# Opening stages of a deformable-attention layer: depthwise taps split between VectorE and TensorE, other engines and buffers for transposes and sampling

## The diff under test

Twenty of the 36 taps become matmuls: ScalarE fills DG with 20 diagonal matrices of tap weights, and TensorE sums the products of these with strided views of QP in PSUM. VectorE keeps 16 taps and adds the two sums. ScalarE, not VectorE, copies the pixel transposes out of PSUM: four tiles ahead of Sign and Ln, twelve behind. The sampling weights have two buffers on either side of the transpose, the transposes of image i+1 are issued ahead of the sampling of image i, and only the two diagonal blocks are computed, by two matmuls of 64 output partitions and 64 columns. The stores of the features start part by part, and keys and values come behind the first group of the bias network's first layer. GpSimd's first feature maps also wait until all pixels are transposed.

```diff
+PE_TAPS = 20
+        DG = at(40976, PE_TAPS * P).rearrange("p (n m) -> p n m", n=PE_TAPS)
-        WS = at(11520, 1024)
-        WST = at(12544, 1024).rearrange("p (k j) -> p k j", k=QT)
+        WS = [late[:, a:a + 1024] for a in (3328, 4352)]
+        WST = [at(a, 1024).rearrange("p (k j) -> p k j", k=QT) for a in (10240, 12544)]
...
# sync
-            sp.wait_ge(s_fs_done, 1)
-            for r in range(6):
-                sp.dma_start(FD[r].rearrange("i j x -> j i x"), FS[:, r, :, :]).then_inc(s_f_stored, 16)
+            for part in range(3):
+                sp.wait_ge(s_fs_done, part + 1)
+                for r in (part, 3 + part):
+                    sp.dma_start(FD[r].rearrange("i j x -> j i x"), FS[:, r, :, :]).then_inc(s_f_stored, 16)
# gpsimd
+            pool.wait_ge(s_xt_mm, TILES)
             pool.wait_ge(f_in, LOADS)
             spread(0)
# scalar
+            act.wait_ge(s_cw_in, 64)
+            for n in range(PE_TAPS):
+                tap = TAPS * TAPS - PE_TAPS + n
+                ins = nc.scalar.activation(DG[:, n, :], ident[:, :], ACT.Copy, scale=v("dw")[:, tap:tap + 1])
+            ins.then_inc(s_dg_done, 1)
...
+            def pixels_first(m):
+                act.wait_ge(s_xt_mm, m + 1)
+                nc.scalar.copy(XT[:, m // QT, m % QT, :], ps[:, 4 + m % 4, :]).then_inc(s_xt_out, 1)
+
+            for m in range(4):
+                pixels_first(m)
             act.wait_ge(s_diff_done, 1)
             nc.scalar.activation(D3, D2, ACT.Sign).then_inc(s_sign_done, 1)
             act.wait_ge(s_diff_done, 2)
             nc.scalar.activation(D4, D4, ACT.Ln).then_inc(s_ln_done, 1)
+            for m in range(4, TILES):
+                pixels_first(m)
+
+            def sampled(i):
+                act.wait_ge(s_kv_mm, i + 1)
+                nc.scalar.copy(KVS[:, i, :], ps[:, 4 + i % 2, 0:J]).then_inc(s_kv_out, 1)
 
             for i in imgs:
                 act.wait_ge(s_wst_mm, i + 1)
+                b0 = 2 * (i % 2)
+                nc.scalar.copy(WST[i % 2], ps[:, b0:b0 + 2, :].rearrange("p a (k j) -> p (a k) j", j=P)).then_inc(s_wst_out, 1)
                 if i:
-                    act.wait_ge(s_kv_mm, i)
-                b0 = 2 * (i % 2)
-                nc.scalar.copy(WST, ps[:, b0:b0 + 2, :].rearrange("p a (k j) -> p (a k) j", j=P)).then_inc(s_wst_out, 1)
-                act.wait_ge(s_kv_mm, i + 1)
-                for g in range(2):
-                    h = slice(GD * g, GD * g + GD)
-                    nc.scalar.copy(KVS[h, i, :], ps[h, 4 + i % 2, h]).then_inc(s_kv_out, 1)
...
             first_high(0, 0)
+            keys_and_values()
             first_high(0, 1)
# vector
-            for tap in range(TAPS * TAPS):
+            for tap in range(TAPS * TAPS - PE_TAPS):
...
+            dve.wait_ge(s_tap_mm, 1)
+            inside = CACC.rearrange("p (i j) -> p i j", i=IMG)[:, :, 0:J]
+            nc.vector.tensor_tensor(inside, ps[:, 1, :].rearrange("p (i j) -> p i j", i=IMG), inside, ALU.add).then_inc(s_acc_done, 1)
-            for m in range(TILES):
-                dve.wait_ge(s_xt_mm, m + 1)
-                nc.vector.tensor_copy(XT[:, m // QT, m % QT, :], ps[:, 4 + m % 4, :]).then_inc(s_xt_out, 1)
...
             for i in imgs:
-                if i:
-                    dve.wait_ge(s_wst_mm, i)
-                nc.vector.tensor_tensor(WS.rearrange("p (y x) -> p y x", x=SIDE),
+                if i >= 2:
+                    dve.wait_ge(s_wst_mm, i - 1)
+                nc.vector.tensor_tensor(WS[i % 2].rearrange("p (y x) -> p y x", x=SIDE),
# tensor
+            pe.wait_ge(s_q_out, CC * NBLK)
+            pe.wait_ge(s_dg_done, 1)
+            for n in range(PE_TAPS):
+                y, x = divmod(TAPS * TAPS - PE_TAPS + n, TAPS)
+                ins = mm(ps[:, 1, :], DG[:, n, :], QP[:, :, y:y + 29:STRIDE, x:x + 29:STRIDE], start=(n == 0), stop=(n == PE_TAPS - 1))
+            ins.then_inc(s_tap_mm, 1)
...
                 for k in range(QT):
-                    ins = mm(ps[:, 4 + i % 2, 0:P], XT[:, b, k, c * P:(c + 1) * P], WST[:, k, :], start=(k == 0), stop=(k == QT - 1))
+                    for g in range(2):
+                        ins = mm(ps[GD * g:GD * g + GD, 4 + i % 2, 0:J], XT[:, b, k, c * P + GD * g:c * P + GD * g + GD],
+                                 WST[i % 2][:, k, J * g:J * g + J], start=(k == 0), stop=(k == QT - 1))
                 ins.then_inc(s_kv_mm, 1)
 
+            turn_weights(0)
             for i in imgs:
-                for g in range(2):
-                    h = slice(GD * g, GD * g + GD)
-                    ins = mm(ps[h, 7, i * J:(i + 1) * J], KVS[h, i, :], QKVW[h, 2, i // 2, :], start=True, stop=True)
-            ins.then_inc(s_vproj, 1)
-            pe.wait_ge(s_kv_ready, 4)
+                if i + 1 < IMG:
+                    turn_weights(i + 1)
+                sample(i)
...
             first_layer(0, 0)
+            keys_and_values()
             for n in range(2):
+                if n:
+                    pe.wait_ge(s_kv_ready, 4)
```

More of the change, by code:

```diff
@@ L228, in build @@
         FM = at(14080, PIX, BF16).rearrange("p (u y x) -> p u y x", u=2, y=SIDE)
-        FS = at(10752, 768, BF16).rearrange("p (r i f) -> p r i f", r=6, i=IMG)
+        FS = late[:, 2560:3328].bitcast(BF16).rearrange("p (r i f) -> p r i f", r=6, i=IMG)
         H2 = [at(a, 2048).rearrange("p (i f) -> p i f", i=4) for a in (40976, 8192)]
@@ L232, in build @@
         GEL = at(38416, 512).rearrange("p (i j) -> p i j", i=IMG)
[L233 to L237, removed]
-        WS = at(11520, 1024)
-        WST = at(12544, 1024).rearrange("p (k j) -> p k j", k=QT)
+        DG = at(40976, PE_TAPS * P).rearrange("p (n m) -> p n m", n=PE_TAPS)
+        D1, D2, D3, D4 = (late[:, a:a + 512] for a in range(0, 2048, 512))
+        WXYF = late[:, 2048:2560]
+        WXY = WXYF.rearrange("p (i a x) -> p i a x", i=IMG, a=2)
+        WS = [late[:, a:a + 1024] for a in (3328, 4352)]
+        WST = [at(a, 1024).rearrange("p (k j) -> p k j", k=QT) for a in (10240, 12544)]
         PSB = at(43024, 512)
@@ L359, in build @@
         s_xt_out = sem("xt_out")
+        s_dg_done = sem("dg_done")
+        s_tap_mm = sem("tap_mm")
         s_acc_done = sem("acc_done")
@@ L732, in _, with keys_and_values @@
             nc.scalar.activation(D4, D4, ACT.Ln).then_inc(s_ln_done, 1)
+            for m in range(4, TILES):
[3 more added lines that the diff above has]
+                nc.scalar.copy(KVS[:, i, :], ps[:, 4 + i % 2, 0:J]).then_inc(s_kv_out, 1)
             for i in imgs:
                 act.wait_ge(s_wst_mm, i + 1)
+                b0 = 2 * (i % 2)
+                nc.scalar.copy(WST[i % 2], ps[:, b0:b0 + 2, :].rearrange("p a (k j) -> p (a k) j", j=P)).then_inc(s_wst_out, 1)
                 if i:
-                    act.wait_ge(s_kv_mm, i)
-                b0 = 2 * (i % 2)
-                nc.scalar.copy(WST, ps[:, b0:b0 + 2, :].rearrange("p a (k j) -> p (a k) j", j=P)).then_inc(s_wst_out, 1)
-                act.wait_ge(s_kv_mm, i + 1)
+                    sampled(i - 1)
+            sampled(IMG - 1)
+            def keys_and_values():
+                act.wait_ge(s_bd_zero, 5)
+                act.wait_ge(s_kproj, 1)
+                act.wait_ge(s_vproj, 1)
                 for g in range(2):
                     h = slice(GD * g, GD * g + GD)
-                    nc.scalar.copy(KVS[h, i, :], ps[h, 4 + i % 2, h]).then_inc(s_kv_out, 1)
-            act.wait_ge(s_bd_zero, 5)
-            act.wait_ge(s_kproj, 1)
-            act.wait_ge(s_vproj, 1)
-            for g in range(2):
-                h = slice(GD * g, GD * g + GD)
-                nc.scalar.activation(KBD[h, :, h], ps[h, 6, :].rearrange("p (i j) -> p i j", i=IMG), ACT.Copy,
-                                     scale=SCALE).then_inc(s_kv_ready, 1)
-                nc.scalar.copy(VBD[h, :, h], ps[h, 7, :].rearrange("p (i j) -> p i j", i=IMG)).then_inc(s_kv_ready, 1)
+                    nc.scalar.activation(KBD[h, :, h], ps[h, 6, :].rearrange("p (i j) -> p i j", i=IMG), ACT.Copy,
+                                         scale=SCALE).then_inc(s_kv_ready, 1)
+                    nc.scalar.copy(VBD[h, :, h], ps[h, 7, :].rearrange("p (i j) -> p i j", i=IMG)).then_inc(s_kv_ready, 1)
             def first_high(it, g):
@@ L1085, in _ @@
             dve.wait_ge(s_q_out, CC * NBLK)
-            for tap in range(TAPS * TAPS):
+            acc = CACC.rearrange("p (r c) -> p r c", c=KV)
+            for tap in range(TAPS * TAPS - PE_TAPS):
                 y, x = divmod(tap, TAPS)
@@ L1089, in _ @@
                 rows = qp_flat[:, first:first + 72 * 136].rearrange("p (r c) -> p r c", c=136)[:, :, 0:32:4]
-                acc = CACC.rearrange("p (r c) -> p r c", c=KV)
                 wt = v("dw")[:, tap:tap + 1]
@@ L1093, in _ @@
                     step(nc.vector.tensor_scalar(acc, rows, wt, None, ALU.mult))
-                elif tap < TAPS * TAPS - 1:
+                else:
```

(53 more changed lines are left out.)

## What the kernel has to compute

```python
x = batchnorm(x)                                   # 2 images, 512 channels, 32 x 32
q = grouped_conv1x1(x, q_w)                        # 8 groups of 64 channels
off = conv(q.reshape(B * G, 64, H, W), off_dw_w,   # depthwise, 6 x 6 taps, stride 4, padding 1
           stride=4, groups=64)                    # -> 8 x 8 positions
off = tanh(einsum(gelu(off + off_dw_b), off_pw_w)) * 4.0
vgrid = grid(8, 8) + off                           # 64 sampled positions for each image and group
kv = grid_sample_bilinear(x.reshape(B * G, 64, H, W), vgrid_scaled)
k, v = grouped_conv1x1(kv, k_w), grouped_conv1x1(kv, v_w)
pos = grid_q[None, :, None, :] - vgrid_scaled[:, None, :, :]
bias = sign(pos) * log(abs(pos) + 1)               # the features
bias = relu(bias @ cpb_w0 + cpb_b0)                # 128 hidden units, for 16 * 1024 * 64 positions
bias = relu(bias @ cpb_w1 + cpb_b1) @ cpb_w2 + cpb_b2
attn = softmax(q * SCALE @ k.T + bias)
```

## Where the time went without the edit

| | before |
|---|---|
| time, median of 3 runs | 4982.69 us (4980.72 to 4986.48) |
| time of the profiled execution | 4977.72 us |
| its span on the core | 4975.9 us |
| PE, DVE, ACT, POOL busy | 4263.3, 3605.8, 2698.0, 791.8 us |
| first query matmul starts | 15.8 us |
| first sampling-weight matrix starts (L1141) | 105.23 us |
| first map of position features starts on POOL (L659) | 118.6 us |
| first hidden activation of the bias network starts (L758) | 147.41 us |

### Its profile

The page is one execution under the profiler, slowest core; times in us unless marked ns, Lnnn a source line. Parts: engine busy times, 40 slices in busy tenths (PEclk is TensorE's granted clock), DMA queues, the critical chain, the costliest instruction groups (busy, mean ns, idle before and its releaser), DMA issues.

```text
span 4975.9 us, 69730 instructions
## 1 busy us (share of the span) xinstructions
PE 4263.3 (86%) x22656; PEld 2580.9 (52%) x22656; DVE 3605.8 (72%) x7728; ACT 2698.0 (54%) x3576; POOL 791.8 (16%) x381
## 2 busy tenths in 40 slices
PE   3899999999999999999769995789874777877773
PEld 2555555555555555555328873445432555655653
DVE  7688888888888888888533222334355999999997
ACT  1677777777777777777421122234321556555564
POOL 1122222222222222222020000000010212221122
PEclk7999999999999999999879996899987777787786
DMA  1000000000000000000120000000000000000000
GB/s 43 2 3 2 3 2 3 2 3 2 3 2 3 3 2 3 2 3 2 35 76 1 1 9 0 17 14 13 22 38 20 3 4 4 4 2 4 4 4 5
DMA packets 39950, 45.63 MB, mean 9 GB/s; under 512 B 20152, under 2 KB 29371, under 8 KB 38591
## 3 DMA queue, kind: packets, MB, share of 16 engines
q1 hardware_dynamic: 39152, 43.90, 2.9%
q10 hardware_dynamic: 720, 0.68, 0.0%
HBM read 35.76 MB, written 8.80 MB: 9 GB/s over the span
## 4 chain that ended last, share of the span: by engine, by line
PE 65%; issue 23%; DVE 5%; POOL 3%; ACT 3%; DMA 1%; DVEq 0%; ACTq 0%; SPq 0%; POOLq 0%
PE psum L1644 12%; PE psum L1655 10%; PE psum L1646 10%; PE psum L1645 9%; PE psum L1810 3%; PE psum L1630 3%; POOL late L700 3%; PE psum L1731 2%; PE psum L1730 2%; PE psum L1732 2%; PE psum L1843 2%; PE psum L1787 1%; PE psum L1724 1%; PE psum L1857 1%; DVE arena L1095 1%
## 5 line engine op out<-in xcount | busy, mean ns | idle before, releaser
L1150 DVE SCALAR_TENSOR_TENSOR h_parts<-psum,h_parts 128x1024 fp32r<-128x1024 f32 x1024 | 1206.4, 1220 | 345.5 <-ACT h_parts L758 345.5
L758 ACT ACTIVATE h_parts<-psum 128x1024 fp32r<-128x1024 f32 x1024 | 994.9, 1024 | 554.7 <-PE psum L1630 554.7
L1644 PE MATMUL psum<-h_parts,w_parts 128*128 128x512 f32 x2044 | 900.3, 440 | 2.5 <-DVE h_parts L1150 2.5
L1646 PE MATMUL psum<-h_parts,w_parts 128*128 128x512 f32 x2044 | 807.8, 395 | 0.0
L1645 PE MATMUL psum<-h_parts,w_parts 128*128 128x512 f32 x2044 | 800.1, 391 | 0.0
L659 POOL TENSOR_TENSOR arena<-arena 128x1024 bf16<-128x1024 bf16 x256 | 487.9, 1906 | 1872.6 <-PE psum L1630 1206.2
L1157 DVE TENSOR_SCALAR arena<-psum,vec 128x512 f32<-128x512 f32 x1024 | 740.5, 751 | 2.7 <-PE psum L1646 1.2
L764 ACT ACTIVATE arena<-psum,vec 128x512 f32<-128x512 f32 x1024 | 699.8, 692 | 5.8 <-PE psum L1646 2.7
L1644 PEld LDWEIGHTS psum<-h_parts,w_parts 128*128 128x128 f32 x2044 | 382.0, 187 | 612.0 <-issue 450.7
L1655 PE MATMUL psum<-arena 128*32 128x512 f32 x4096 | 545.5, 605 | 0.9 <-ACT arena L764 0.9
L1646 PEld LDWEIGHTS psum<-h_parts,w_parts 128*128 128x128 f32 x2044 | 383.7, 188 | 90.4
(11 more groups left out here) (293 smaller groups left out, 5445.2 us busy)
## 6 DMA issues: line engine op xcount, KB each, us to landing
arena<-feature_parts SPq DMA_DIRECT2D x512, 2.2 KB
arena<-in_mlp_w SPq DMA_DIRECT2D x2, 4096.0 KB, 15.2
arena<-in_qkv_a SPq DMA_DIRECT2D x8, 768.0 KB, 4.3
arena<-in_x SPq DMA_DIRECT2D x4, 1024.0 KB, 9.8
position_bias<-arena SPq DMA_DIRECT2D x256, 16.0 KB
arena<-position_bias SPq DMA_DIRECT2D x8, 512.0 KB, 3.5
arena<-in_f_q_w SPq DMA_DIRECT2D x1, 4096.0 KB
out_x<-arena SPq DMA_DIRECT2D x16, 256.0 KB, 2.3
```

The source lines that it names most:

```text
L758: nc.scalar.activation(h1[:, g % 2, 0, two, :], ps[:, two, :], ACT.Relu).then_inc(s_hi_done, 1)
L1150: nc.vector.scalar_tensor_tensor(h1[:, g % 2, 1, two, :], ps[:, two, :], 0.0, h1[:, g % 2, 0, two, :].bitcast(F32), ALU.max, ALU.subtract) ...
L1644: mm(z, w1p[:, 0, :], hi, start=True, stop=False)
L1646: mm(z, w1p[:, 1, :], hi, start=False, stop=True).then_inc(s_z2_done, 1)
```

## On the chip

The edit saved 0.77% of the run time.

| | before | after |
|---|---|---|
| time, median | 4984.58 us (4980.72 to 4988.59) | 4946.82 us (4944.28 to 4948.52) |
| profiled execution, its span | 4977.72, 4975.9 us | 4948.52, 4946.7 us |
| sum of the taps complete | 86.65 us | 79.5 us |
| first sampling-weight transposes start | 106.60 us | 92.91 us |
| first hidden activation starts | 147.41 us | 110.5 us |

The medians are of four runs each, side by side. The ratio is 0.9923, 95% interval [0.9909, 0.9936]: 37.8 us less, and the interval lies clear of 1. The forecast of 4936 us was 10.8 us too low, inside its range of 4927 to 4949.

What follows compares the result with a forecast made beforehand. The prediction took one serial chain up to the bias network's unedited main loop as the bound. Savings of 24.5 + 3.5 + 14 + 5 = 47 us turn 4982.7 into about 4936 us, range 4927 to 4949.

Steps and rivals of the forecast that it cites:

- taps, to the finished sum: Opening chain: sixteen VectorE taps end at 61.3 us, TensorE's twenty near 60, sum about 0.7 us; 24 to 25 us off.
- from the sum to the first sampling transposes: Pixel copies and position arithmetic before sampling: sampling can start at 78 us instead of 106, 3 to 4 us more gained.
- sampling of eight images: Eight images one after another: copy leaves the chain, 19 to 26 us where 35.5 were spent, about 14 us off.
- keys and values: Before the first hidden activation: keys and values leave the chain, about 5 us off.
- The forecast's worst case: Half-clock taps (37 us), non-overlapping sampling (5 us an image), ScalarE's copies, loop 0.5% slower: 4993 us; slower given chance 0.01.
- The copies moved to ScalarE: PSUM pixel copies, about 0.6 us each: four delay Sign and Ln by 1 to 2 us, twelve end near 78 us.
- the filling: Start-up of the overlapped sampling, counted with the eight images in the 19 to 26 us.
- The half-width products: Sampling on TensorE: thirty-two quarter-size products at the small value matmuls' pace, 32 in 1.1 us.
- The features' round trip through DRAM: Features leave earlier, so their round trip should not bind; no size given.

## Review

### Why the prediction was right in direction and 11 us too optimistic

The main cause of what was measured: the kernel's opening stages are one serial chain, and the change took 36.9 us out of it (the first hidden activation starts at 110.5 instead of 147.41 us); the median fell by 37.8 us, 4984.58 to 4946.82, and the bias network behind it kept its length (2245.3 and 2244.5 us from its first hidden activation to its last). It fell short of the 47 us forecast because the tap matmuls read their moving operand in steps of 16 bytes: each took 0.92 us, where the same forty took 0.44 us each on adjacent elements. Point by point:

| part of the chain | forecast | measured |
|---|---|---|
| taps, to the finished sum | 24 to 25 us | 7.2 us (86.65 to 79.5) |
| from the sum to the first sampling transposes | 3.5 us | 6.5 us (19.95 to 13.4) |
| sampling of eight images | 14 us | 18.2 us (35.45 to 17.24) |
| keys and values | 5 us | 5.0 us (5.36 to 0.38) |
| sum | 47 us | 36.9 us |

**Taps: the step that failed.** The forecast priced the tap matmuls by the query matmuls, which have the same shape, eight instructions in 3.71 us, and got 18.6 us for forty, hidden behind VectorE's sixteen taps. They took 36.87 us, and VectorE stood idle for 17.24 us. The queries read 512 adjacent elements, the taps every fourth one: same shape, other access pattern. Two runs show it. With the taps reading adjacent elements, forty instructions took 17.44 us and the whole kernel 4930.75 us, 16 us less than the change. With five patterns in one kernel, an instruction took 0.92 us on the strided windows, 0.90 us on one long row with the same step, 0.53 us at a step of 8 bytes, 0.46 us on short rows of adjacent elements and 0.43 us on one long row of them. Neither the short rows nor the accumulation in one bank did it. Nor did the clock: in the kernel after it was granted at its upper level of 2.4 GHz (1.00) throughout, and in the run with five patterns, where it fell to 0.50 for some 3 us, the strided windows still came 0.92 us apart. Nor did VectorE beside it, since the pace stayed when VectorE had ended. The forecast's worst case had these twenty products at half clock, 37 us. They took that long at full clock: the number came true by another cause.

The Trainium skill bears on this: on the page "SBUF — State Buffer", section Specifications (TRN2), cachelines are 16 bytes and at least two hits on each are needed for full bandwidth. By that rule a step of 16 bytes, with one hit, misses full bandwidth. The runs agree in direction: 0.90 to 0.92 us with one element read out of each 16 bytes, 0.48 us with two, about 0.57 us where each row of a window begins and ends with a single one, 0.43 us with all four. That the rows differ by this, and not by the step alone, is read from one run.

**The split followed from that price.** At 1.84 us a tap on TensorE and 1.27 us on VectorE, twenty and sixteen don't balance. With fourteen on TensorE and 22 on VectorE the sum came at 69.2 us instead of 79.5, and the kernel took 4936.74 us, by coincidence just what had been forecast for twenty. With none on TensorE it took 4954.56 us, so as shipped the taps bring 8 us, not 24. A part of that is the clock. Without them the first activation came 8.5 us later, though the sum came only 7.2 us later: TensorE, idle for 44 us, ran the offsets' matmuls at a granted clock of 0.50 (1.87 us instead of 1.06) and the pixel transposes at a mean of 0.60 (6.10 us instead of 5.43).

**The copies moved to ScalarE: right, and undersized.** Twelve copies did end behind the position arithmetic, and sampling waited for them. The stretch from the sum to the first sampling transposes was put at 16 us and took 13.4. One term of it: ScalarE's four copies ahead of Sign and Ln took 1.95 us, 0.49 us each back to back, where about 0.6 had been scaled from a longer one. No run took this part back alone; it is read from the two chains.

**Sampling: right, and undersized.** The forecast was 2.0 to 3.0 us an image and 19 to 26 us in all, with the filling; it became 2.10 and 17.2 us, since the second image's transposes fill the first one's copy. (The middle of 19 to 26 is 13 us off 35.5, not the 14 that were added up.) The half-width products came out at the optimistic end: 32 instructions in 1.08 us, the pace of the value matmuls that the forecast had taken as its lower bound, against 1.79 us for sixteen full-width ones. Both halves of the change were priced alone: with full-width products an image took 2.66 us and the first activation came 4.9 us later (4953.22 us in all); with the images one after another, 3.28 us an image, it came 7.9 us later (4956.54 us). The shorter images account for 15.4 of the 18.2 us. The rest, 2.7 us, lay in the forecast's 35.5 us without being named: in the kernel before, the first image ran at a granted clock of 0.51 behind 10.2 us of idle TensorE and took 6.73 us instead of 4.03; in the kernel after, sampling ran at 1.00 from its start.

**Keys and values: right.** Behind the first group of the first layer they no longer hold up the first activation, 5.0 us where 5 were forecast. No run put them back alone; behind the first activation, the second layer's matmuls idle 0.5 us for ScalarE's copies of them. The features' round trip through DRAM didn't bind either: GpSimd's first maps began at 100.92 us, before sampling was over.

The total fell into the range only because errors of opposite sign met, which is luck: 17 us too much for the taps, 7 us too little for copies and sampling.

### What to carry to other kernels

Price a matmul by one with the same access pattern of the moving operand, not only the same shape; where none is in the trace, give the strided case a range from the adjacent pace to a little over twice that (0.43 to 0.92 us here). When work is split over two engines, read who waits at the join: idle time of one of them (17.24 us here) says by how much the split is off, and the measured price of a unit on each engine gives the right one. In a serial chain, issuing the next item's first step ahead of this item's last takes every engine but the slowest out of the period, so what is then left to shorten is that engine's own work.

### What the runs showed of the hardware that was not expected

- TensorE's f32 instruction of 512 columns takes 0.43 us on adjacent elements, 0.46 us in rows of 8, 0.48 or 0.57 us at a step of 8 bytes, by the column at which the rows start, and 0.90 to 0.92 us at a step of 16 bytes. The last held at granted clocks of 0.50 and 1.00 alike. VectorE's taps, on windows with the same step, kept their 1.27 us beside TensorE's reads and without them.
- GpSimd's feature maps and VectorE's sampling weights take longer when they run together. Both are tensor-tensor operations. In the timeline of the kernel after, two of GpSimd's take 4.74 us, where a later one takes 1.90 us, and two of VectorE's take 5.24 us where two took 2.36:

```profile
94.02 2.36 DVE L1159 TENSOR_TENSOR late<-late 128x1024 f32<-128x1024 f32 x2 [1.46 <-PE psum L1628]
...
100.92 4.74 POOL L662 TENSOR_TENSOR arena<-arena 128x1024 bf16<-128x1024 bf16 x2 [86.09 <-DMA arena<-feature_parts]
...
101.50 5.24 DVE L1159 TENSOR_TENSOR late<-late 128x1024 f32<-128x1024 f32 x2 [0.88 <-PE psum L1628]
...
106.80 0.86 PEld L1628 LDWEIGHTS psum<-ident,late 128*128 128x128 f32 x8 [0.18 <-DVE late L1159]
```

  It held up TensorE's weight loads by 0.18 us only, since the second buffer took up the rest. That the one slows the other is read from their running together; no run kept them apart.
- The stretch from the MLP's last activation to GpSimd's first one-hot difference, which no kernel here changes, took 933.3 to 943.0 us in the eight profiled executions. What makes it vary stays open. Differences in the opening stages were therefore read from the first activation, and from medians only beside it.
